# Expert weights from 16-bit parts, and one transpose for a group's maxima, in a two-layer transformer tower

### What does this kernel compute?

```python
def _svd_moe(x, Wm, U, S, V, b, idx, gates):
    main = jnp.einsum('bsd,od->bso', x, Wm)
    Ug, Sg, Vg = (U[idx], S[idx], V[idx])
    xv = jnp.einsum('bsd,bkrd->bksr', x, Vg)
    xvs = xv * Sg[:, :, None, :]
    eo = jnp.einsum('bksr,bkor->bkso', xvs, Ug)
    expert = jnp.einsum('bkso,bk->bso', eo, gates)
    return main + expert + b
...
q = _svd_moe(hidden_states, qWm, qU, qS, qV, qb, top_idx, gates) * SCALE
k = _svd_moe(hidden_states, kWm, kU, kS, kV, kb, top_idx, gates)
v = _svd_moe(hidden_states, vWm, vU, vS, vV, vb, top_idx, gates)
attn = jax.nn.softmax(jnp.einsum('bhsd,bhtd->bhst', q, k), axis=-1)
ctx = jnp.einsum('bhst,bhtd->bhsd', attn, v)
...
out = _svd_moe(ctx, oWm, oU, oS, oV, ob, top_idx, gates)
```

### Which lines change?

The factor is split on GpSimd into two 16-bit parts after it is scaled, `vall` is split once on VectorE in the start of the first layer (with a scale that `sall` takes back), and an expert product becomes three 16-bit products for each half. The maxima are kept in the order head, tile, so that both parts of a group are one tile of 128x32, turned in one transpose and copied as 32x128. BANKS and FIRST of the first layer are other tables. The lists of the work ahead of each layer's first item, formerly built by functions, are written out in a table, in the same order.

```diff
-BANKS = {False: dict(x="A", m="T", q0="A", k0="T", ct1="A", o0="A", o1="T", wo="T", q1="B", k1="A", ct0="T", v0="T", v1="B", t0="A", t1="B", wq="B", wk="A", wv="B", pl="B"),
+BANKS = {False: dict(x="A", m="T", q0="B", k0="A", ct1="B", o0="B", o1="T", wo="T", q1="T", k1="B", ct0="B", v0="A", v1="A", t0="T", t1="B", wq="T", wk="A", wv="A", pl="T"),
...
 FIRST = dict(
-    PE="""0:q1_/1/0,pv/-1/3.0 1:m/0/1,x/-1/3 2:v0_/1/0 3:v0/1/0,q1/1/0,ct1/-1/0 5:m/0/2,o0_/-1/0,o0/-1/0,o1_/-1/0,o1/-1/0
-    6:k1_/1/0 7:k1/1/0,pv/0/0.0,v1_/1/0 8:pv/0/1.0 9:m/0/3 10:x/0/0,v1/1/0 11:x/0/1,pv/0/2.0,pl/-1/0 12:t0/2/0,t1/2/0
-    13:m/1/0,x/0/2 14:k0_/2/0,k0/2/0,q0_/2/0 15:q0/2/0,ct0/0/0""",
-    DVE="""1:m/0/1,x/-1/3 3:pns/2/0,v0/1/0 4:m/0/2,q1/1/0 5:o0/-1/0,o1/-1/0,lns/-1/0 7:k1/1/0,lna/-1/0 8:pna/2/0 9:m/0/3,x/0/0
-    10:v1/1/0 11:x/0/1,pl/-1/0 12:m/1/0,x/0/2 14:k0/2/0 15:q0/2/0""",
...
+    PE="""0:pv/-1/3.0,m/0/1 2:x/-1/3 3:q1_/1/0,q1/1/0,v0_/1/0 4:v0/1/0,ct1/-1/0 5:m/0/2,o0_/-1/0,o0/-1/0,o1_/-1/0,o1/-1/0
+    6:pv/0/0.0,k1_/1/0 7:x/0/0,k1/1/0 8:v1_/1/0,v1/1/0 9:pv/0/1.0,m/0/3 11:x/0/1,pv/0/2.0,t0/2/0,t1/2/0
+    13:m/1/0,x/0/2,q0_/2/0 14:q0/2/0,k0_/2/0 15:pl/-1/0,k0/2/0,ct0/0/0""",
+    DVE="""0:m/0/1 2:x/-1/3 3:q1/1/0 4:pns/2/0,m/0/2,v0/1/0 5:o0/-1/0,o1/-1/0,lns/-1/0 7:x/0/0,lna/-1/0,pna/2/0,k1/1/0
+    9:v1/1/0,m/0/3 11:x/0/1 12:m/1/0 13:x/0/2,q0/2/0 15:k0/2/0,pl/-1/0""",
...
             def fits(m, value, _):
...
+                link(v.tensor_scalar(vfit[:], all_sum[:, 1], TOP / 64, FAR * FAR, ALU.mult, ALU.min))
+                link(v.tensor_scalar(vfit[:].bitcast(I32), vfit[:].bitcast(I32), 0x7F800000, None, ALU.bitwise_and))
+                link(v.reciprocal(vunfit[:], vfit[:]))
+                link(v.tensor_tensor(vunfit[:], vunfit[:], fit["f"][:], ALU.mult))
+                for i, a in enumerate("qkvo"):
+                    link(v.tensor_scalar(vallh[a][:, 0, :], vall[a][:], vfit[:, i:i + 1], None, ALU.mult))
+                    link(v.scalar_tensor_tensor(out=vallh[a][:, 1, :], in0=vall[a][:], scalar=vfit[:, i:i + 1], in1=vallh[a][:, 0, :],
+                                                op0=ALU.mult, op1=ALU.subtract))
...
                 def max_rows(m, value, g):
                     before_use(pe, value, "m", g)
                     pe.wait_ge(s["max_split"], value(lambda m: slot(m, g) + 1))
-                    rows = bank[ph.bank_of["m"]][0:2 * GH, :].bitcast(F16)
-                    for i in range(NT):
-                        last = nc.tensor.transpose(rows[:, i * P:(i + 1) * P], mh[:, i, :, :].rearrange("p a j -> p (a j)"), identh[:])
+                    rows = bank[ph.bank_of["m"]][0:2 * GH * NT, :].bitcast(F16)
+                    last = nc.tensor.transpose(rows[:, 0:P], mh[:].rearrange("p a j i -> p (a j i)"), identh[:])
...
                         if c == 0:
                             before_use(pe, value, "w" + a)
-                            pe.wait_ge(s["uc_ready"], value(lambda m: uc_count(m, a)))
-                        last = mm(bank[ph.bank_of["w" + a]][:, c * D:(c + 1) * D], vall[a][:, c * P:(c + 1) * P], uc[a][:], start=True, stop=True)
+                            pe.wait_ge(s["uc_split"], value(lambda m: uc_count(m, a)))
+                        for no, (of_v, of_u) in enumerate(PRODUCTS):
+                            last = mm(bank[ph.bank_of["w" + a]][:, c * D:(c + 1) * D], vallh[a][:, of_v, c * P:(c + 1) * P], uch[a][:, of_u, :],
+                                      start=(no == 0), stop=(no == 2))
...
-                    nc.vector.tensor_copy(mrow[:], bank[ph.bank_of["m"]][0:2 * GH, :].bitcast(F16)[:, 0:TOK]).then_inc(free[ph.bank_of["m"]], 1)
+                    nc.vector.tensor_copy(mrow[:], bank[ph.bank_of["m"]][0:2 * GH * NT, :].bitcast(F16)[:, 0:P]).then_inc(free[ph.bank_of["m"]], 1)
...
                         nc.gpsimd.tensor_scalar(uc[a][:], uall[a][:], coef_b[a][:, 0:1], None, ALU.mult).then_inc(s["uc_ready"], 1)
+                        hold(pool, s["uc_ready"], value(lambda m: uc_count(m, a)))
+                        nc.gpsimd.tensor_copy(uch[a][:, 0, :], uc[a][:]).then_inc(s["uc_high"], 1)
+                        hold(pool, s["uc_high"], value(lambda m: uc_count(m, a)))
+                        nc.gpsimd.tensor_tensor(uch[a][:, 1, :], uc[a][:], uch[a][:, 0, :], ALU.subtract).then_inc(s["uc_split"], 1)
...
-                        sp.dma_start(qstack[MAX0 + a:P:HALF, g], mrow[a * GH:(a + 1) * GH, :]).then_inc(d_max[g], 16)
+                        sp.dma_start(qstack[MAX0 + a:P:HALF, g], mrow[a * GH * NT:(a + 1) * GH * NT, :]).then_inc(d_max[g], 16)
```

More of the change, by code:

```diff
@@ new lines @@
+    6:pv/0/0.0,k1_/1/0 7:x/0/0,k1/1/0 8:v1_/1/0,v1/1/0 9:pv/0/1.0,m/0/3 11:x/0/1,pv/0/2.0,t0/2/0,t1/2/0
+    13:m/1/0,x/0/2,q0_/2/0 14:q0/2/0,k0_/2/0 15:pl/-1/0,k0/2/0,ct0/0/0""",
+    DVE="""0:m/0/1 2:x/-1/3 3:q1/1/0 4:pns/2/0,m/0/2,v0/1/0 5:o0/-1/0,o1/-1/0,lns/-1/0 7:x/0/0,lna/-1/0,pna/2/0,k1/1/0
+    9:v1/1/0,m/0/3 11:x/0/1 12:m/1/0 13:x/0/2,q0/2/0 15:k0/2/0,pl/-1/0""",
+    ACT="""0:pv/-1/3.0 3:q1/1/0,ct1/-1/0 5:pv/0/0.0 7:k1/1/0 8:hs/-1/0,xs/2/0 9:pv/0/1.0 11:pv/0/2.0,t0/2/0,t1/2/0 13:q0/2/0
@@ L77 @@
+    15:k0/2/0,ct0/0/0""",
+    POOL="""0:cs/-1/3 2:mh/0/2,vc/0/3,nm/0/0,mh/0/3 4:rb/0/0 6:hs/-1/0 8:xs/2/0,mh/1/0 9:pg/3/0 10:cs/0/0 11:cs/0/1
+    12:vc/1/0,cs/0/2 14:mh/1/1,vc/1/1,vc/1/2,pa/3/0""",
+    SP="""0:sr/0/3 1:md/0/1,sw/1/0 2:sr/1/0 5:rs/0/0 6:ps/2/0 7:prep/3/0 9:md/0/2 10:st/-1/0,sr/1/1 11:sw/1/1,md/0/3
+    13:sr/1/2,s2/-1/0 14:md/1/0""",
 )
@@ L93 @@
 )
+START = {
+    False: """-1:prep/0/0,sl/0/0,sk/0/0,pg/0/0,sk/0/1,sa/0/0,pa/0/0,ps/0/0,pns/0/0,nm/-2/0,sd/0/0,pna/0/0,xs/0/0
+    -1:sb/0/0,sm/0/0,prep/1/0,sn/0/0,pg/1/0,t0/0/0,t1/0/0,sq/0/0,q0_/0/0,q0/0/0,sq/0/1,k0_/0/0,k0/0/0
+    -1:sw/0/0,q1_/0/0,q1/0/0,k1_/0/0,k1/0/0,sw/0/1,sr/0/0,sr/0/1,sq/0/2,v0_/0/0,v0/0/0,v1_/0/0,v1/0/0
+    -1:vc/0/0,vc/0/1,vc/0/2,sr/0/2,pa/1/0,ps/1/0,sf/0/0,sz/0/0,M/0/0.0,M/0/0.1,M/0/0.2,M/0/0.3,mh/0/0
+    -1:M/0/1.0,M/0/1.1,M/0/1.2,M/0/1.3,mh/0/1,m/0/0,md/0/0,pns/1/0,nm/-1/0,pna/1/0,xs/1/0,t0/1/0,t1/1/0
+    -1:q0_/1/0,q0/1/0,k0_/1/0,k0/1/0,sw/1/0,prep/2/0,pg/2/0,pa/2/0,sg/0/0,sh/0/0""",
+    True: """-1:prep/0/0,gm/0/0,g/0/0,t0/0/0,t1/0/0,uq/0/0,uk/0/0,uv/0/0,wq_/0/0,wq/0/0,wk_/0/0,wk/0/0,wsq/0/0
+    -1:wsk/0/0,q0_/0/0,q0/0/0,k0_/0/0,k0/0/0,sw/0/0,q1_/0/0,q1/0/0,k1_/0/0,k1/0/0,sw/0/1,sr/0/0,sr/0/1
+    -1:prep/1/0,wv_/0/0,wv/0/0,wsv/0/0,v0_/0/0,v0/0/0,v1_/0/0,v1/0/0,vc/0/0,vc/0/1,vc/0/2,sr/0/2,uq/1/0
+    -1:uk/1/0,gz/0/0,M/0/0.0,M/0/0.1,M/0/0.2,M/0/0.3,M/0/0.4,M/0/0.5,M/0/0.6,M/0/0.7,M/0/0.8,M/0/0.9
+    -1:M/0/0.10,M/0/0.11,M/0/0.12,M/0/0.13,M/0/0.14,M/0/0.15,mh/0/0,M/0/1.0,M/0/1.1,M/0/1.2,M/0/1.3,t0/1/0
+    -1:M/0/1.4,M/0/1.5,M/0/1.6,M/0/1.7,t1/1/0,m/0/0,md/0/0,M/0/1.8,M/0/1.9,M/0/1.10,M/0/1.11,wq_/1/0,wq/1/0
+    -1:M/0/1.12,M/0/1.13,M/0/1.14,M/0/1.15,mh/0/1,wk_/1/0,wk/1/0,wsq/1/0,wsk/1/0""",
+}
 def rows(table):
@@ L127, in __init__ @@
         self.work = {engine: rows(table) for engine, table in (SECOND if second else FIRST).items()}
-        self.before = self.prologue()
+        self.start = rows(START[second])
+        self.before = {row[1:] for row in self.start}
         self.chain = dict(x=1) if second else dict(x=1, pns=2, lns=2)
@@ L145, in roots @@
         return [] if self.second else [("nm", n, 0)]
[L147 to L172, removed]
     def epilogue(self):
@@ L184, in tokens @@
         if n == -1:
-            return self.before
+            return [row[1:] for row in self.start if row[0] < 0]
         if n == ITEMS:
@@ L195, in tokens @@
                 out.append(("Ms", n + dm, (ahead, k)))
+            if n == 0:
+                out += [row[1:] for row in self.start if row[0] == block]
             out += [(kind, n + of, x) for at, kind, of, x in work if at == block]
@@ L260, in tower @@
     Wh = {a: sb(f"wh_{a}", [P, KC, 2, D], F16) for a in "qkvo"}
[L261 to L264, removed]
+    mf = [sb(f"mf{i}", [P, GH, NT], F32) for i in range(2)]
+    msmall = sb("msmall", [P, GH, NT], F32)
+    mh = sb("mh", [P, 2, GH, NT], F16)
+    mrow = sb("mrow", [2 * GH * NT, P], F16)
     rden = sb("rden", [P, NT, GH], F32)
@@ L286, in tower @@
     uc = {a: sb(f"uc_{a}", [P, D], F32) for a in "qkvo"}
+    uch = {a: sb(f"uch_{a}", [P, 2, D], F16) for a in "qkvo"}
+    vallh = {a: sb(f"vallh_{a}", [P, 2, D], F16) for a in "qkvo"}
+    vfit, vunfit = (sb(x, [P, 4], F32) for x in ("vfit", "vunfit"))
     sall = sb("sall", [P, 4], F32)
@@ L338, in setup @@
         part_sum = sb("part_sum", [P, 4, 4], F32)
-        bound = sb("bound", [P, 2, 4], F32)
-        all_sum = sb("all_sum", [P, 2, 4], F32)
-        size2 = sb("size2", [P, 3, 4], F32)
+        bound = sb("bound", [P, 3, 4], F32)
+        all_sum = sb("all_sum", [P, 3, 4], F32)
+        size2 = sb("size2", [P, 3, 8], F32)
         s_w, s_pe, s_chain, s_sums, s_parts = sem("su_loads"), sem("su_products"), sem("su_chain"), sem("su_sums"), sem("su_parts")
@@ L458, in bounds @@
```

(25 more changed lines are left out.)

### What did one profiled run look like?

How to read it: one execution, slowest core, us unless ns; L and a number is a source line. 1 busy time by engine, 2 the same in 40 slices (tenths; PEclk the granted TensorE clock), 3 DMA queues, 4 the chain that set the end, 5 groups by cost and what they waited for, 6 DMA issues and landing times.

```text
span 1673.8 us, 42935 instructions
## 1 busy us (share of the span) xinstructions
PE 1459.2 (87%) x12951; PEld 689.4 (41%) x12951; DVE 1327.9 (79%) x2480; ACT 1110.4 (66%) x1749; POOL 788.6 (47%) x1598
## 2 busy tenths in 40 slices
PE   3487777887878877379999999999999999999997
PEld 2255555555555555222333333334333343333332
DVE  6477887777777875368998988989898989988982
ACT  2355555555555555117887888788788878887876
POOL 5366666666665655423353344344333434343322
PEclk9688888998998997569999999999999999999999
DMA  6445555455555542122222222222232223222211
GB/s 178 126 152 163 171 164 158 157 168 169 175 163 166 162 146 84 38 88 83 81 67 85 91 80 79 89 85 71 90 95 85 60 91 97 68 84 83 74 49 38
DMA packets 173751, 182.36 MB, mean 109 GB/s; under 512 B 21185, under 2 KB 165481, under 8 KB 173681
## 3 DMA queue, kind: packets, MB, share of 16 engines
q1 hardware_dynamic: 170608, 173.07, 33.3%
q0 software_dynamic: 3072, 8.39, 1.7%
HBM read 96.20 MB, written 83.89 MB: 108 GB/s over the span
## 4 chain that ended last, share of the span: by engine, by line
PE 52%; DVE 3%; ACT 1%; issue 1%; SPq 0%; DMA 0%; POOL 0%; DVEq 0%; POOLq 0%
PE ctxp L773 14%; PE sc L708 9%; PE mx L718 5%; PE bankT L708 3%; PE bankA L860 3%; PE bankB L849 3%; PE bankB L832 3%; PE bankA L849 3%; PE bankA L832 3%; DVE mf L956 2%; PE bankB L792 2%; PE bankB L785 1%; PE bankB L860 1%; PE bankA L817 1%; PE bankA L802 1%
## 5 line engine op out<-in xcount | busy, mean ns | idle before, releaser
L956 DVE TENSOR_REDUCE mf<-mx 128x1 f32<-128x512 f32 x1024 | 661.5, 684 | 78.8 <-PE mx L718 69.7
L890 ACT ACTIVATE prob<-sc,unfit_f 128x512 f32<-128x512 f32 x688 | 453.7, 694 | 115.0 <-PE sc L708 112.2
L718 PE MATMUL mx<-kstack,qstack 56*128 56x512 f16 x1024 | 349.9, 391 | 8.4 <-DVE mf L956 4.0
L773 PE MATMUL ctxp<-prob,vp 128*32 128x512 f32 x2048 | 269.2, 604 | 0.0
L890 ACT ACTIVATE prob<-bankT,unfit_f 128x512 f32<-128x512 f32 x336 | 232.7, 693 | 37.4 <-PE bankT L708 36.0
L890 ACT ACTIVATE prob<-sc,unfit_a 128x512 f32<-128x512 f32 x256 | 172.5, 689 | 116.0 <-PE sc L710 116.0
L708 PE MATMUL sc<-qstack,kstack 58*128 58x512 f16 x688 | 245.3, 384 | 1.1 <-ACT prob L890 1.0
L958 DVE TENSOR_REDUCE mf<-mx 128x4 f32<-128x512 f32 x256 | 170.9, 682 | 46.1 <-PE mx L720 45.5
L1103 POOL TENSOR_SCALAR msmall<-mf 128x16 f32<-128x16 f32 x128 | 32.7, 256 | 363.4 <-DVE mf L956 347.8
L710 PE MATMUL sc<-qstack,kstack 58*128 58x128 f16 x1024 | 103.3, 228 | 83.5 <-DVE mf L958 65.2
L1069 POOL COPY vp<-vs 128x64 f32<-128x64 f32 x512 | 95.1, 238 | 96.8 <-DVE vs L991 95.4
(11 more groups left out here) (279 smaller groups left out, 2621.2 us busy)
## 6 DMA issues: line engine op xcount, KB each, us to landing
kstack<-k_stack SPq DMA_DIRECT2D x256, 96.0 KB, 2.2
qstack<-q_stack SPq DMA_DIRECT2D x256, 96.0 KB, 2.3
q_stack<-part_q SPq DMA_DIRECT2D x64, 256.0 KB, 2.2
k_stack<-part_k SPq DMA_DIRECT2D x64, 256.0 KB, 2.4
res<-h_rows SPq DMA_DIRECT2D x32, 512.0 KB, 3.8
pe_t<-in_c_pe SPq DMA_DIRECT2D x16, 512.0 KB, 3.9
h_rows<-emb_t SPq DMA_DIRECT2D x16, 512.0 KB, 2.7
q_stack<-part_q SPq DMA_DIRECT2D x64, 128.0 KB, 2.1
```

The lines of the kernel that those rows point to most:

```text
L718: return mm(to[:], qstack[rows, g, jj, t * P:(t + 1) * P], kstack[rows, g, jj, :], start=True, stop=True)
L773: last = mm(ctxp[32 * j:32 * j + 32, :], vp[:, step, h, :], prob[:, at + j, :], start=(step == 0), stop=(step == ph.steps - 1))
L890: nc.scalar.activation(prob[:, at, :], scores[ph.score_bank[g * NB + k]][:], ACT.Exp, scale=unfit[fam][:, 0:1]).then_inc(s["exp_done"], 1)
L956: ins = nc.vector.tensor_reduce(to[:, t, j:j + 1], maxima[ph.max_bank[g * NB + k]][:], AX.X, ALU.max, negate=True)
```

### What were the times without the change?

| what | value |
|---|---|
| median of 3 runs | 1677.81 us (1676.81 to 1678.23) |
| profiled execution: own time, span | 1675.63 us, 1673.8 us |
| mean granted TensorE clock | 0.93 of full speed |
| busy: TensorE, VectorE, ScalarE, GpSimd | 1459.2, 1327.9, 1110.4, 788.6 us |
| TensorE's weight loads | 689.4 us |

### Did it help?

The kernel now needs 1.5% less time.

The changed kernel takes 1653.01 us (median of 4, 1651.03 to 1653.33) against 1677.31 us of the kernel before beside it: 24.3 us less, a ratio of 0.9848 with a 95% interval of 0.9832 to 0.9864. The profiled execution took 1652.99 us with a span of 1651.2 us, and the mean granted clock is 0.934 of full speed against 0.93.

The account below looks back on a forecast made before the run. TensorE was taken to bound the second layer, which decides most of the time, and alternating waits the first. 1677.8 - 28 (second layer) - 18 (first layer) + 7 (paid once) = 1639 us, range 1610 to 1665.

Parts of the forecast that it names:

- The sizes in the second layer: Second layer: engine time saved by cheaper products (20 us), one transpose per group (13 us) and shorter copy (8 us), 41 us.
- A product was put at 0.3 us less: Second layer, TensorE: six 16-bit passes at 0.82 us replace four passes at 1.13 us; 20 us over 64 products.
- the turn at 0.2: Second layer, TensorE: one transpose instead of four for a group's maxima saves about 0.2 us, 13 us over 64 groups.
- the copy at 0.12: Second layer, VectorE: copying 32x128 instead of 8x512 is about 0.12 us shorter, 8 us over 64 groups.
- of these 41 us I count 28: Second layer: of 41 us saved on TensorE and VectorE, 28 us were counted as coming back in the kernel's time.
- taken with a caution: Second layer: TensorE's 99.8% overstates the pressure as pipelined matmuls' busy spans overlap, but saved work returns at least in part.
- in the loop this should hide: Second layer, GpSimd: two more operations per factor, 5 us per item on an engine busy 41%, should hide in the loop.
- The first layer's 18 us: First layer, bound by alternating waits: the shorter turn and new order of work gain 18 us, the least certain term.
- The 7 us paid once: About eight VectorE splits after the bounds and three longer GpSimd factor chains at the second layer's start cost 7 us.
- The case that the forecast named for a slower kernel: First layer's new order costs 3 us more per item, 48 us; second layer gives 25; near 1705 us; slower 0.09.

### Why the time came out as it did

The forecast was 1639 us with a range of 1610 to 1665; the kernel took 1653.0. The direction and the range held, and 24 us came where 39 were counted. The main cause of the 24 us is a shorter first layer: it ended 16.8 us earlier, and the second layer, which was to bring the larger part, gave 5.8 us (2.6 to 5.8 by three traces that share its program).

The new order of work is enough for the shorter first layer: with the turn of the maxima put back to four transposes and the new order kept, the kernel still took 1657.0 us against 1675.1 before, and the first layer ended 18.3 us earlier than before. It is not the only way to such a time. With the old order kept and all else changed the kernel took 1658.6 us against 1676.7, which is 18.1 us less as well, so the two overlap; how much the order is worth by itself is not settled, since no run has both put back beside the new expert products. Nor is it shown which wait the new order takes away: over 430 us of that layer TensorE is idle for 87 us before and 92 after, and its scores wait 51.4 us for VectorE's reductions before, and 55.4 us for the rows of the maxima after.

*The sizes in the second layer were right.* A product was put at 0.3 us less and got 0.30; the turn at 0.2 and got 0.16; the copy at 0.12 and got 0.20. Over 64 each that is 19 + 10 + 13 = 42 us, against 41 forecast.

*The share that comes back was wrong.* The step that failed is "of these 41 us I count 28", the share of the saved engine time that was to return as time. The loop's item fell from 57.24 to 56.88 us, 0.36 of 2.6 us that TensorE and VectorE saved per item. Two things in the runs bear on the rest.

The larger: most of the work taken off TensorE in that loop does not come back as time. Its busy time of 599 in 600 us was taken with a caution, but still as a sign that relief returns. In the trace its weight loads wait 159 of 600 us for ScalarE to free a bank of scores, and they waited 156 before the change. That these waits are the reason is argued and not shown; the share that returns was measured. Where TensorE lost 1.74 us an item outright (one 16-bit product computed in place of three, against the same kernel with all three, the value weights split early in both), the item fell by 0.53 us, 30% (41% over the whole layer). A copy on VectorE made 0.2 us longer for each group cost nothing. The Trainium skill says in "Perfetto Trace Analysis", Identifying the Most-Contended Engine, that the share of time in which matmuls are busy is not a good measure of how close one is to roofline, since they are pipelined. This case agrees in so far as a busy share of 99% did not tell how little of a saving returns.

The smaller: "in the loop this should hide" was wrong for GpSimd. The engine is busy 48% of the time, but its list is in order, and the two longer factor splits stood ahead of the value weights' split, which TensorE needs next. TensorE waited 0.42 us an item (4.2 us in 10). With that split moved ahead of the two, the wait was gone and the item fell from 56.88 to 56.41 us. That is shown for the loop alone: from the start of the second layer's gate to the end the two traces take 968.6 and 968.3 us, so what the order of this list costs the whole kernel is open. As it stands, the expert part gave nothing: undone alone, the kernel took 1650.1 us against 1653.0, with an item of 57.02 us and 2.2 us less at the start of the layer.

*The first layer's 18 us was right in size, but its two causes do not add.* The forecast gave no working for it and called it the least certain term, so that it came out near 16.8 us is in part luck. With the old order kept, the shorter turn alone took an item there from 38.29 to 37.89 us. With the new order it took nothing off: 37.47 us with four transposes, 37.57 with one. In the new order the rows of one group's maxima are ready at 380.5 us of the trace and sent only at 387.05, behind four other transfers on SyncE, and TensorE stands 4.5 us for them in that item; an earlier copy only waits longer. Sending them ahead of those transfers took the kernel to 1633.3 us and an item to 35.74. Then TensorE waited for VectorE's reductions again, 44.5 us in 430, and the four transposes cost 0.10 us an item, so why the turn is worth 0.40 us beside the old order and nearly nothing beside the new one, even without that stand, is not settled. The 0.40 us rests on one trace each, and traces of one and the same first layer differ by 0.24 us an item.

*The 7 us paid once, for the splits of `vall` and the longer factor chains at the second layer's start, were too many.* The splits of `vall` at the start of the first layer cost nothing that shows (the first item's result stands at 121.3 us against 121.1), and the longer factor chains at the start of the second cost 2.2 us: GpSimd's subtraction for the first query weights starts 13.26 us after the gate, not 11.02.

*The case that the forecast named for a slower kernel* had the new order cost 3 us an item in the first layer and the second layer give 25. Both were off: the order gained, and the second layer gave 5.8.

### What carries over to other kernels?

Price what an engine saves by the wait that ends last in its stage: in a loop where the engine also waits for others' buffers, try on the chip how much a plain removal of its work returns (30% in the loop here) before counting on it. A helper engine or DMA queue that works through its list in order delays by what stands in front, not by how busy it is: before work is added to a list, look at who waits for the next entries, and put the one that is needed soonest first. Two changes that act on one stage are to be timed apart and together, since they may be taking away the same wait.

### What did the runs show of the hardware?

VectorE's copy from PSUM goes by the elements of a partition and not by the number of partitions: 8x512 took 404 ns, 32x512 (the same 128 columns read four times) took 401, 32x128 took 202. The Trainium skill says in "VectorE: DVE Perf Modes", Why `tensor_reduce` can't reduce along partition axis, that the lanes of the partitions are independent pipelines along the free dimension; these three times agree.

Three of four transposes saved less than three quarters: a group's turn went from 0.39 to 0.23 us, since four of 8 columns in a row overlap (219 ns for one and 0.39 us for all four, so 0.06 us for each after the first) and one of 32 columns takes 230 ns where one of 8 took 219.

A wait of 4.5 us that ended with a DMA's rows stands in the trace as "issue", with no releaser; its cause stands in the rows of the tile itself, its copy at 380.5 us and its send at 387.05. With the rows sent earlier that wait was gone, and the kernel took 1633.3 us in place of 1653.0.
